# The steep ramp of the top-p mask in step 1: made by ScalarE between two probes, instead of by VectorE

**Profiler page.** The page is one execution under the profiler, slowest core; times in us unless marked ns, Lnnn a source line. Parts: engine busy times, 40 slices in busy tenths (PEclk is TensorE's granted clock), DMA queues, the critical chain, the costliest instruction groups (busy, mean ns, idle before and its releaser), DMA issues. The chain is left out here.

```text
span 2786.0 us, 34685 instructions
## 1 busy us (share of the span) xinstructions
PE 2211.1 (79%) x9598; PEld 1662.7 (60%) x9598; DVE 1810.0 (65%) x6105; ACT 1017.1 (37%) x1389; POOL 743.5 (27%) x1950
## 2 busy tenths in 40 slices
PE   5999987999998786789888898898894630419996
PEld 3777765777776573666667666676673520406664
DVE  3755576565557644888788888888888848404332
ACT  4333332333333215465565564655652200102221
POOL 0000000000000004554645545545453300153333
PEclk9999998999999895889898898898996865559998
DMA  2111110111111011011110111111110018123332
GB/s 91 50 54 53 53 51 29 53 53 53 53 53 51 29 33 53 26 54 34 53 55 33 53 45 44 53 45 45 53 33 29 29 33 308 39 89 58 58 61 37
DMA packets 56553, 151.88 MB, mean 55 GB/s; under 512 B 6832, under 2 KB 38256, under 8 KB 55856
## 3 DMA queue, kind: packets, MB, share of 16 engines
q1 hardware_dynamic: 41632, 125.29, 13.9%
q0 software_dynamic: 14736, 24.84, 4.3%
HBM read 123.30 MB, written 26.81 MB: 54 GB/s over the span
## 5 line engine op out<-in xcount | busy, mean ns | idle before, releaser
L493 ACT ACTIVATE AT<-bank 128x512 f32<-128x512 f32 (+1 forms) x364 | 203.4, 566 | 561.1 <-PE bank L374 561.1
L392 PE MATMUL bank<-Xa,AT 128*128 128x256 f32 x1352 | 347.4, 405 | 0.0
L344 POOL DMA_DIRECT2D h_dram<-hb x52 | 31.4, 605 | 1124.3 <-DVE hb L722 1113.2
L392 PE MATMUL bank<-X,AT 128*128 128x256 f32 x1352 | 322.3, 382 | 8.4 <-ACT AT L493 8.4
L486 ACT COPY L<-bank 128x512 f32<-128x512 f32 (+1 forms) x364 | 192.3, 551 | 345.4 <-PE bank L433 341.3
L423 PE MATMUL bank<-Xf,adj 128*128 128x257 f32 x1352 | 311.4, 387 | 0.0
L423 PE MATMUL bank<-X,adj 128*128 128x257 f32 x1352 | 309.7, 386 | 0.0
L423 PEld LDWEIGHTS bank<-Xf,adj 128*128 128x128 f32 x1352 | 256.0, 192 | 73.5 <-issue 37.7
L423 PEld LDWEIGHTS bank<-X,adj 128*128 128x128 f32 x1352 | 254.6, 191 | 72.6 <-issue 37.1
L392 PEld LDWEIGHTS bank<-Xa,AT 128*128 128x128 f32 x1352 | 267.1, 206 | 42.4 <-ACT AT L493 7.8
L392 PEld LDWEIGHTS bank<-X,AT 128*128 128x128 f32 x1352 | 245.8, 191 | 42.3 <-ACT AT L493 14.6
(11 more groups left out here) (304 smaller groups left out, 3564.8 us busy)
## 6 DMA issues: line engine op xcount, KB each, us to landing
adj<-in_adjT SPq DMA_DIRECT2D x104, 832.0 KB, 4.5
xgs<-xg SPq DMA_DIRECT2D x59, 129.0 KB, 2.1
h_dram<-hb POOLq DMA_DIRECT2D x52, 128.0 KB, 2.0
W1e<-in_W1e SPq DMA_DIRECT2D x1, 4096.0 KB, 22.3
W2e<-in_W2e SPq DMA_DIRECT2D x1, 4096.0 KB, 31.5
Xf<-in_x SPq DMA_DIRECT2D x1, 3328.0 KB, 12.7
hx<-h_dram POOLq DMA_DIRECT2D x26, 128.0 KB, 2.4
xs<-h_dram SPq DMA_DIRECT2D x1, 3328.0 KB, 12.8
```

The lines of the kernel that those rows point to most:

```text
L344: pool.dma_start(dst, hb[:, p:p + 1, :]).then_inc(h_out, 16)
L392: last = pe.matmul(psA[:, 0:D], AT[:, (p * NG + g) % 2, y, :], Xa[:, jt, 0:D], start=(jt == 0), stop=(jt == T - 1))
L493: act.activation(AT[:, gb, 0:n, :], psT[gb][:, 0:n * P].rearrange("p (y n) -> p y n", y=n), ACT.Relu).then_inc(t_ev, 1)
```

**Timings so far.**

| what | before |
| --- | --- |
| median time of 3 runs | 2790.33 us (2789.75 to 2791.82) |
| the profiled execution's own time | 2787.5 us |
| its span | 2786.0 us |
| PE busy | 2211.1 us (79%) |
| DVE busy | 1810.0 us (65%) |
| ACT busy | 1017.1 us (37%) |
| POOL busy | 743.5 us (27%) |
| 1180 to 1380 us (in step 1): PE, DVE, ACT, POOL busy | 171.54, 166.61, 116.33, 101.50 us |
| the same stretch: granted clock of TensorE | 0.90 |
| first and last of the 26 aimed cut-offs read by VectorE (L634) | at 1096.2 and 2193.9 us |

**Computes.**

```python
q = X @ W1.T @ W2.T
k = X @ W3.T
probs = jax.nn.softmax(q @ k.T, axis=-1)          # 3327 x 3327
idx = jnp.argsort(-probs, axis=-1)
sp = jnp.take_along_axis(probs, idx, axis=-1)
cs = jnp.cumsum(sp, axis=-1)
keep_sorted = cs - sp < 0.9
...
A = probs * mask
A = A / jnp.maximum(A.sum(-1, keepdims=True), 1e-12)
# in step(): Xf = R @ Xf; Xa = A @ Xa; Z = Z + Xf @ U1[n].T + Xa @ U2[n].T
```

**Modification.** In step 1 VectorE no longer makes the ramp. It first writes nv = -v * STEEP, and ScalarE makes M = E * STEEP + nv in one Identity pass that stands between the first and the second probe of the next tile; for the last tile it stands by itself. VectorE waits for M before the second pass of the mask. STEEP becomes 2 to the 66th in both steps, so that the product with it is exact. In step 0 VectorE makes the ramp as before.

```diff
-STEEP = 1e20
+STEEP = 2.0 ** 66
...
                         for r in range(HALVINGS - 1):
                             between(r + 1)
+                            if r == 1 and there(i - 1):
+                                steep(i - 1, 1 - p)
                             act.wait_ge(probe_ok, i * (HALVINGS - 1) + r + 1)
                             act.activation(QK[:, 0:N], E[:, p, 0:N], ACT.Relu, bias=ntb[:, 0:1],
                                            accum_out=pr[:, 0:1]).then_inc(probed0, 1)
...
+                    def steep(i, p):
+
+                        act.wait_ge(v_ok, i + 1)
+                        act.activation(M[:, 0:N], E[:, p, 0:N], ACT.Identity, bias=nv[:, 0:1], scale=STEEP).then_inc(m_ok, 1)
...
                             exponentials(k + 1, 1 - p)
+                        if s == 1 and there(k) and not there(k + 1):
+                            steep(k, p)
...
                         TT, v, Fg, Fe = c(0), st[:, 0:1], st[:, 1:2], st[:, 2:3]
+                        if s == 1:
+                            dve.tensor_scalar(nv[:, :], v, -STEEP, None, ALU.mult).then_inc(v_ok, 1)
...
-                        dve.reciprocal(sinv[:, p:p + 1], c(8))
-
-                        link(dve.tensor_scalar(M[:, 0:N], E[:, p, 0:N], v, STEEP, ALU.subtract, ALU.mult))
+                        reciprocal_of_sum = dve.reciprocal(sinv[:, p:p + 1], c(8))
+
+                        if s == 0:
+                            link(dve.tensor_scalar(M[:, 0:N], E[:, p, 0:N], v, STEEP, ALU.subtract, ALU.mult))
+                        else:
+                            link(reciprocal_of_sum)
+                            dve.wait_ge(m_ok, i + 1)
                         dve.scalar_tensor_tensor(E[:, p, 0:N], M[:, 0:N], c(7), E[:, p, 0:N],
                                                  ALU.add, ALU.min).then_inc(a_ok, 1)
```

More of the change, by code:

```diff
@@ L244, in step @@
             hx_in = [sem(f"hx_in{h}_{s}") for h in range(2)]
-            (adj_used, qw_ok, lg_ps, lg_ev, cl_ok, e_ok, a_ok, t_ps,
+            (adj_used, v_ok, m_ok, qw_ok, lg_ps, lg_ev, cl_ok, e_ok, a_ok, t_ps,
              t_ev, at_used, xw_ok, xt_ps, xt_ok, z_ps, h_ok, h_out, ce_ok, ch, g_ok, pch, probe_ok, probed, probed0, s_ok, last_ok, lasted) = (
                 sem(f"{name}_{s}") for name in (
-                    "adj_used", "qw_ok", "lg_ps", "lg_ev", "cl_ok", "e_ok", "a_ok", "t_ps",
+                    "adj_used", "v_ok", "m_ok", "qw_ok", "lg_ps", "lg_ev", "cl_ok", "e_ok", "a_ok", "t_ps",
                     "t_ev", "at_used", "xw_ok", "xt_ps", "xt_ok", "z_ps", "h_ok", "h_out", "ce_ok", "ch", "g_ok", "pch", "probe_ok", "probed", "probed0", "s_ok", "last_ok", "lasted"))
@@ L760, in build @@
         SG = sb("SG", [P, 1])
+        nv = sb("nv", [P, 1])
         ntb = sb("ntb", [P, 1])
```

**Outcome.** Change in run time: +1.7%.

The changed kernel takes 2837.36 us (median, 2836.19 to 2839.04), the kernel before 2790.78 us on the same chip: a ratio of 1.0167, 95% interval 1.015 to 1.0185. It is 46.6 us slower.

What follows compares the result with a forecast made beforehand. The prediction took step 1 to be bound by a loop of dependences, one lap per tile, mostly on VectorE. It added 48 us to 2790.3 us for 2838 us, 8 in 10 between 2824 and 2853.

Steps and rivals of the forecast that it cites:

- What bounds step 1: Middle of step 1: a loop of dependences, one lap per tile, mostly on VectorE; 26 laps, one every 43.9 us.
- The gain that was to be lost: VectorE's masking pass in step 1 starts some 0.8 us earlier, but this is lost waiting for the last probe's threshold.
- The term of 1.9 to 2.0 us a lap, 48 us in all: Last probe in step 1 starts later: 1.9 to 2.0 us per lap, in about 25 laps, 48 us.
- The way to the other side: Last probe's threshold has slack, so the shorter mask counts: 0.8 us back in 25 laps, 2770 us; faster 0.06.
- ScalarE's cost of the ramp: In step 1, a ScalarE pass over 3327 columns takes 3.07 us, so M is ready near 1671.6.

**Why the prediction was right.**

**What bounds step 1.** The prediction took a loop of one lap per tile through VectorE and GpSimd: aimed cut-off, selection of the cut-off v, mask, rows, last probe, next aim. The runs bear it out. The mean lap grew by 1.93 us (43.91 to 45.84 us), and leaving VectorE's 1.93 us ramp out of the unchanged kernel took 44.1 us off.

**The main cause.** The change is slower because the second probe of the next tile now stands in ScalarE's program order behind a wait for v and a pass of 3.07 us, and the last probe's threshold comes from it. (A probe is a pass over the tile that measures what lies above a threshold; GpSimd makes the next threshold from it. nv is v times a constant, which VectorE writes for ScalarE.) In the changed kernel the chain from the moment that v is known is: nv and hand-over 0.18 us, ramp 2.97, second probe 6.20, GpSimd's threshold 2.00, start of the last probe 0.16; together 11.51 us, where VectorE had come to the last probe 9.81 us after v. With VectorE making the ramp as before, and a pass that nobody reads put behind the same wait, the kernel took 2837.02 us, as slow as the changed one at 2837.36. With ScalarE's ramp cut to half its columns, the pass (from its start to that of the next) and the mean lap both shrank by 1.38 us and the time to 2800.97 us. The granted clock of TensorE, 0.878 before and 0.870 after, has no part in these 11.51 us, which hold no work of TensorE.

**The gain that was to be lost.** The prediction said that the masking pass would come 0.8 us earlier and that this would be lost in waiting for the threshold. It came 0.87 us earlier (3.35 us after nv instead of 4.22 us after v), and VectorE then waited 2.54 us for the threshold. The prediction also said that the exponentials and the first probe would come ahead of v and add nothing: ScalarE stood idle for 3.60 us before its ramp, waiting for nv.

**The term of 1.9 to 2.0 us a lap, 48 us in all.** Measured: 1.93 us in the mean lap, 48.2 us over the laps of the traces, 46.6 us in the medians. That the mean fits so well is in part luck. In the turn that was read, as in nearly all others, the last probe came 1.70 us later relative to v, and laps 3 to 23 grew by 1.78 us each, a little less than forecast. Two laps that the prediction did not treat apart made up for it: the first grew by 3.92 us, and lap 24, whose selection takes a second round, by 3.05 us. In the first lap the last probe came 2.16 us later relative to v (11.53 instead of 9.37), and the next aimed cut-off came 11.84 instead of 10.08 us after the last probe began, as GpSimd had before brought its bracket up to date ahead of that probe.

**A piece that was missing.** The prediction used the time at which the threshold had come before, 1677.84, and not why it came then. By GpSimd's usual answer of 2.04 us to a probe it would have come at 1675.07. It came later because GpSimd's first operation after the probe took 2.99 us instead of 0.19: it ended when VectorE's masking pass did. So ScalarE's side had about 3 us of slack. A 3.07 us pass alone (2794.49 us) or the wait for v alone (2795.94 us) fit into it nearly. Only both together did not: in the turn that was read they put the start of the second probe, relative to v, 4.59 us later (from 1.44 us before v to 3.15 us after nv began). The sum came out right since it laid both end to end.

**The way to the other side.** It was that the threshold has slack enough, so that the shorter mask counts (2770 us). The slack exists, about 3 us, but is smaller than the delay of 4.59 us. The shorter mask does count where the threshold is in time: without any ramp on either engine the kernel took 2745.87 us. How much the 0.87 us that ScalarE's ramp saves would be worth by itself, no run shows.

**ScalarE's cost of the ramp.** The profile has 3.07 us for 3327 columns, and 1.68 us for 1663. The Trainium skill, "ScalarE: Activation LUTs", section "What ACT_TABLE_LOAD costs", gives about 280 ns plus 0.833 ns a column for a pass with a bias from memory. An estimate from that page is 3.05 and 1.67 us, which these rows bear out.

**What to carry to other kernels.**

Work moved to an engine that is idle most of the time is paid for in that engine's program order: everything behind it waits both for its input and for its length, and the question is how late the next result that somebody needs may come. Here a pass of 3.07 us by itself (which added 2.0 us of delay, as 1.09 us of it fell into idle time) and a wait of 1.7 us by itself were nearly free, and both in a row, 4.6 us of delay, cost 47 us. Moving ScalarE's ramp one place on, behind the second probe, did not help either: it took 2850.98 us, as the masking pass then came 8.1 to 9.6 us after v in laps 3 to 23 instead of 4.2. Before moving a piece, read on both engines how long after the moved piece's input the next hand-over is due, and lay wait, piece and what follows it end to end. A busy time that falls on the bottleneck engine (here 45 us on VectorE) says nothing about the end.

**What the runs showed of the hardware.**

A small GpSimd operation on one number per row took 0.19 us while VectorE did short operations or stood still, and 2.99, 1.95, 1.64 or 1.36 us where it began inside VectorE's masking pass, which reads two full tiles; where both rows were read side by side it ended within 0.1 us of that pass. The operation behind it took 3.68 us, against 0.33 us elsewhere, where it began there, and ended 0.2 us after that pass. Another, at the start of the last probe, took 3.74 us against 0.29. The Trainium skill, "SBUF — State Buffer", section "Who interferes with whom", states that a VectorE instruction with two SBUF inputs contends with a GpSimd instruction that reads SBUF. The section "Summary: rules for kernel authors" of the same page of the Trainium skill adds that the one that comes second is blocked fully; the durations here agree. ScalarE's passes over 3327 columns took 3.05 to 3.08 us at all times in step 1, beside either kind of VectorE work.

What this does to a reading: such held time counts as busy on GpSimd. Of its 743.5 us before, about 70 us were two small operations held by the masking pass, by turns the one and the other, and they vanished in the changed kernel with no gain in time. And one engine's slow pass can hide a delay of another: the second probe could come about 2 us later at a cost of 4.5 to 6.0 us in all, since GpSimd's answer was waiting for the masking pass anyway.
